# GpSimd's bias adds and slice splits in a one-core transformer kernel, placed elsewhere

### What does this kernel compute?

```python
h = L0_tok_ref(x, ...)                         # embedding, attention one, relu FFN, global layer norms
h = h + L0_attn_ref(_layernorm(h), ...)        # attention two, causal, softmax over the queries
h = h + L0_ffn_ref(_layernorm(h), ...)         # gated FFN, the weights of which are merged for each row
...
W2m = W2 + jnp.einsum('be,edf->bdf', g, tv_W2) # g: the gates of 8 task vectors, one set per row of the batch
b2m = b2 + g @ tv_b2
res = x + (relu(x @ W1m.T + b1m) @ W2m.T + b2m)
return (res - mu) * rsqrt(var + LN_EPS) * lng + lnb
```

### What does the change do?

The adds of the last bias row become a stage of GpSimd's pipeline of attention two. Of the adds of the second biases ten stay ahead of the last stage and six go into its turns; VectorE now waits for one row's adds at a time. Six of the eight slices are split in the turns in which attention two drains, where before two came ahead of attention two and four within it. The scaled shift `nm1` on VectorE, one operation of two elements per partition, becomes two operations of one element. One GpSimd square root (`root(0)`) goes ahead of a split.

```diff
@@ -1034,8 +1034,10 @@
             def shift_h(b, u):
                 after(dve, rstd1_ready, b + 1)
                 after(dve, n_ready, b - 1)
-                dve.scalar_tensor_tensor(nm1[:, u, :], mv1[:, u, :, 0], -1.0, rs1[:, u, :],
-                                         mult, mult).then_inc(shift1_ready, 1)
+                for k in range(2):
+                    ins = dve.tensor_scalar(nm1[:, u, k:k + 1], mv1[:, u, k, 0:1], rs1[:, u, k:k + 1], -1.0,
+                                            mult, mult)
+                ins.then_inc(shift1_ready, 1)
 
             def add_hn(b, u):
                 after(dve, n_ready, b + 1)
@@ -1148,9 +1150,8 @@
 
 
             def residual_d(b, u):
-                if isinstance(b, int) and b == 0:
-                    dve.wait_ge(mb_ready, NB)
-                    dve.wait_ge(hlb_ready, NB)
+                dve.wait_ge(mb_ready, b + 1)
+                dve.wait_ge(hlb_ready, b + 1)
                 after(dve, out_ready, b + 1)
                 dve.tensor_tensor(r_s[:, u, :], bank[6 + u][:, 0:T], x13[:, b, :], add).then_inc(res_ready, 1)
 
@@ -1232,8 +1233,8 @@
                                        ALU.subtract).then_inc(lo_pool, 1)
 
             split_x(0, 0)
+            root(0)
             split_x(1, 1)
-            root(0)
             pipeline(pool, [(split_hidden, 2), (skip(2, split_x), 0)], NCH)
             def split_tv2(k):
                 pool.wait_ge(tv2_rounded, k + 1)
@@ -1242,13 +1243,12 @@
 
             split_tv2(0)
             split_tv2(1)
+            pool.wait_ge(bparts_dve, 2)
             root(1)
-            split_tv2(2)
-            split_tv2(3)
-
-            def split_more(b, u):
-                if isinstance(b, int) and b in (1, 3, 5, 7):
-                    split_tv2(4 + b // 2)
+
+            def split_more(i):
+                if NB <= i < NB + 6:
+                    split_tv2(2 + i - NB)
 
             def rstd_h(b, u):
                 held_until(pool, aggr1_ready, b + 1)
@@ -1264,25 +1264,29 @@
                 after(pool, m_ready, b - 1)
                 pool.tensor_tensor(rs2[:, u, :], ve2[:, u, :], nhalf[:, 0:2], ALU.pow).then_inc(rstd2_ready, 1)
 
+            twice = lambda t: t.rearrange("p (k d) -> p k d", k=2)
+
+            def add_bias_row(b, u):
+                after(pool, m_ready, b + 1)
+                pool.tensor_tensor(twice(res2[:, b, :]), twice(res2[:, b, :]),
+                                   lng[:, 1, :].unsqueeze(1).to_broadcast([P, 2, D]), ALU.add).then_inc(hlb_ready, 1)
+
             def keep_m(b, u):
                 after(pool, m_ready, b + 1)
                 pool.tensor_copy(x13[:, b, :], x13_s[:, u, :]).then_inc(m_kept, 1)
 
-            pipeline(pool, [(rstd_h2, 7), (keep_m, 8), (rstd_h, 0), (split_more, 0)], NB)
-
-
-            pool.wait_ge(bparts_dve, 2)
-            pool.wait_ge(h2_ready, NB)
-            pool.wait_ge(m_ready, NB)
-            twice = lambda t: t.rearrange("p (k d) -> p k d", k=2)
-            with pool.Fori(0, NB) as b:
-                pool.tensor_tensor(twice(res2[:, b, :]), twice(res2[:, b, :]),
-                                   lng[:, 1, :].unsqueeze(1).to_broadcast([P, 2, D]), ALU.add).then_inc(hlb_ready, 1)
+            pipeline(pool, [(rstd_h2, 7), (keep_m, 8), (rstd_h, 0), (add_bias_row, 9)], NB, in_tail=split_more)
+
+
             pool.wait_ge(m_kept, NB)
             pool.wait_ge(biases_ready, 5)
-            with pool.Fori(0, NB) as b:
+
+            def add_second_bias(b):
                 pool.tensor_tensor(twice(x13[:, b, :]), twice(x13[:, b, :]),
                                    b2m[:, b, :].unsqueeze(1).to_broadcast([P, 2, D]), ALU.add).then_inc(mb_ready, 1)
+
+            for b in range(10):
+                add_second_bias(b)
 
 
             def split_d(b, u):
@@ -1300,7 +1304,11 @@
                 after(pool, o_ready, b - 1)
                 pool.tensor_tensor(rs1[:, u, :], ve1[:, u, :], nhalf[:, 0:2], ALU.pow).then_inc(rstd3_ready, 1)
 
-            pipeline(pool, [(split_d, 0), (rstd_d, 3)], NB, unroll=4)
+            def second_bias_later(b, u):
+                if 10 + b < NB:
+                    add_second_bias(10 + b)
+
+            pipeline(pool, [(split_d, 0), (rstd_d, 3), (second_bias_later, 1)], NB)
 
 
 def kernel(**inputs):
```

### What did one profiled run look like?

How to read it: one execution, slowest core, us unless ns; L and a number is a source line. 1 busy time by engine, 2 the same in 40 slices (tenths; PEclk the granted TensorE clock), 3 DMA queues, 4 the chain that set the end, 5 groups by cost and what they waited for, 6 DMA issues and landing times. The chain is left out here.

```text
span 299.2 us, 6138 instructions
## 1 busy us (share of the span) xinstructions
PE 268.3 (90%) x1814; PEld 242.2 (81%) x1814; DVE 237.8 (79%) x723; ACT 162.5 (54%) x451; POOL 167.1 (56%) x240
## 2 busy tenths in 40 slices
PE   5999999978999996178889999989899899999991
PEld 4899999966777774057779998979899899999990
DVE  1898888966668867457899999877769729999985
ACT  2165555662646537347789998544000287777640
POOL 1532236113766746564455554236969676888762
PEclk9999999997999999659999999999979999999997
DMA  7994000000000000000000000000000001111111
GB/s 214 375 432 181 2 1 2 1 0 2 0 0 1 2 2 0 0 0 2 1 2 1 1 3 1 3 1 0 2 2 0 0 2 35 38 36 37 37 55 53
DMA packets 6559, 11.44 MB, mean 38 GB/s; under 512 B 504, under 2 KB 5240, under 8 KB 6144
## 3 DMA queue, kind: packets, MB, share of 16 engines
q1 hardware_dynamic: 6528, 11.06, 10.4%
HBM read 8.96 MB, written 2.10 MB: 37 GB/s over the span
## 5 line engine op out<-in xcount | busy, mean ns | idle before, releaser
L848 ACT ACTIVATE z_all<-bank,b1m 128x256 f32<-128x256 f32 x64 | 25.1, 476 | 18.4 <-PE bank L707 18.4
L1192 POOL TENSOR_SCALAR onehot<-z_all,res 128x256 fp32r<-128x256 int32 x16 | 14.8, 928 | 32.7 <-PE bank L465 26.6
L717 PE MATMUL bank<-w2m,z_all 128*128 128x128 f32 x256 | 31.0, 275 | 0.0
L1231 POOL TENSOR_TENSOR hid_lo<-hid_act,hid_hi 128x512 fp32r<-128x512 f32 x16 | 20.7, 1299 | 17.5 <-ACT hid_hi L772 16.5
L717 PEld LDWEIGHTS bank<-w2m,z_all 128*128 128x128 f32 x256 | 29.9, 192 | 0.0
L1176 DVE SCALAR_TENSOR_TENSOR prob<-qk_s,rs,res 128x128 f32<-128x128 f32 x32 | 25.4, 833 | 1.2 <-DVE qk_s L1167 0.7
L1293 POOL TENSOR_TENSOR x_lo<-w1m,x_hi 128x512 fp32r<-128x512 f32 x16 | 21.0, 1312 | 0.0
L705 PE MATMUL bank<-w_hi,x_hi 128*128 128x256 f32 x64 | 19.6, 306 | 0.9 <-DVE w2m L1119 0.8
L984 DVE TENSOR_SCALAR hid_hi<-bank,nbvec 128x512 fp32r<-128x512 f32 x16 | 12.0, 747 | 10.3 <-PE bank L545 9.4
L746 ACT ACTIVATE probT<-bank 128x512 f32<-128x512 f32 x16 | 9.6, 597 | 19.4 <-PE bank L483 19.4
L841 ACT ACTIVATE w_hi<-mT 128x256 fp32r<-128x256 f32 x16 | 6.9, 431 | 23.5 <-DVE w2m L1119 21.7
(11 more groups left out here) (228 smaller groups left out, 933.4 us busy)
## 6 DMA issues: line engine op xcount, KB each, us to landing
tv<-in_tv_W SPq DMA_DIRECT2D x2, 2048.0 KB, 16.5
out<-prob SPq DMA_DIRECT2D x16, 128.0 KB, 1.8
z_all<-in_x SPq DMA_DIRECT2D x1, 1024.0 KB, 8.2
later_in<-in_later SPq DMA_DIRECT2D x1, 647.0 KB
z_all<-in_x SPq DMA_DIRECT2D x2, 256.0 KB, 4.8
z_all<-in_x SPq DMA_DIRECT2D x1, 512.0 KB, 6.2
res<-in_ffn SPq DMA_DIRECT2D x1, 512.0 KB, 9.0
res<-in_tables SPq DMA_DIRECT2D x1, 261.5 KB, 2.8
```

The lines of the kernel that those rows point to most:

```text
L717: mm = pe.matmul(o_b[u][:, k * P:(k + 1) * P], hid2[:, u, f, k * P:(k + 1) * P], w2m[:, b, f, :], start=(f == 0), stop=(f == FCH - 1))
L848: act.activation(hid2[:, u, f, :], bank[2 * u + f // 2][:, f % 2 * T:(f % 2 + 1) * T], ACT.Relu, bias=b1m[:, f, b:b + 1]).then_inc(relu2_a ...
L1231: pool.tensor_tensor(hid_lo[:, f, :], hid_act[:, k, :], hid_hi[:, f, :].bitcast(F32), ALU.subtract).then_inc(lo_pool, 1)
```

### What were the times without the change?

| what | us |
|---|---|
| median of 3 runs | 302.64 |
| the profiled execution, its own time | 300.99 |
| its span in the profile | 299.2 |
| PE busy, DVE busy, POOL busy | 268.3, 237.8, 167.1 |
| turn of attention two on DVE (the maxima at 152.87 and 156.76) | 3.89 |
| DVE's negation of the maxima (L1058) at 148.93, at 153.81 | 1.14, 0.15 |
| GpSimd's loop of 16 last-bias-row adds (L1279), from 206.38 | 12.04 |
| DVE's last merge add ends, PE's first product of the last stage starts | 237.59, 237.64 |
| turn of the last stage on PE (its chain groups at 256.13 and 259.59) | 3.46 |

### What was expected?

VectorE was taken to pace attention two, a loop through GpSimd the last stage. 302.6 - 3.3 + 2.7 + 1.0 + 2.0 + 2.2 gave about 307, put at 306.0 us; range 300.0 to 309.5, 8 times in 10.

### What happened to the run time?

The kernel now needs 2.0% more time.

With the change the kernel takes 307.57 us (median of 4 runs, 306.97 to 309.85), beside 302.52 before (median of 4 runs, 301.32 to 303.06): a ratio of 1.0197, 95% interval 1.0157 to 1.0236, so it is slower, and whether by 2% the interval leaves open. The profiled executions took 306.97 and 300.99 us, and their spans are 305.2 and 299.2 us.

A forecast was written before the change was run, and what follows sets the result against it.

The forecast's parts named there:

- GpSimd's loops behind attention two are not on the path: Behind attention two: GpSimd's second-bias loop ends at 232.45 us, VectorE's merge adds at 237.59; emptying GpSimd there buys almost nothing.
- GpSimd operations hold some VectorE operations beside them: Attention two: beside a slice split the shift took 1.21 us, not 0.15, the negation 1.07, not 0.15; a third stall cost 0.99.
- 3.3 us gained in attention two by the splits taken out: Attention two: without splits there the VectorE stalls go, and with about 0.3 us less at its entrance, some 3.3 us gained.
- the 1.0 us for the two-part shift: Attention two, VectorE: the second shift operation adds some 0.07 us a turn, about 1.0 us lost.
- 2.7 us lost to the adds in the settled turns: Attention two: the bias add holds VectorE's normalization from 158.35 until 158.73, 0.38 us a turn, 2.7 over seven turns.
- 2.0 us lost in the drain: Drain of attention two: six splits of 1.26 us beside the adds may hold back the scaled values; 2.0 us taken.
- 2.2 us lost in the last stage: Last stage: second-bias adds of 0.70 us, three or so at full price in GpSimd's loop, also holding VectorE; about 2.2 us.
- VectorE may reorder its waits around the adds: VectorE around the bias adds: the reason given for a likeliest case of 306.0 us where the sum was about 307.

### Why was the prediction right in its direction, and which sizes it missed?

The main cause of the 5 us lost is the drain of attention two, the turns behind the last variance of its first norm. There GpSimd now runs a bias add (0.72 us) and a slice split (1.26 us) one right after the other, and VectorE's scaling of the values, which TensorE waits for, is held by them. The scaling is two instructions; in the worst turn the first ended only with the add and the second only with the split, and both took 1.97 us instead of 0.48. The drain went from 25.43 to 31.21 us. With the six splits alone taken out of it, it took 26.62 us and the kernel 301.86; with the adds alone taken out of all turns of attention two, 27.66 and 302.07; the kernel before, measured beside these two, took 301.75.

The forecast was 306.0 us, slower with a chance of 0.62; 307.57 was measured, inside its range. That its sum of about 307 came still nearer is luck: it was too low by 3.8 us in the drain and by 1.1 in the merges behind it, and too high by 2.4 ahead of the drain and by 1.1 in the last stage. Point by point:

- **That GpSimd's loops behind attention two are not on the path: right.** Without them GpSimd idles 13.18 us, and the stretch up to the last stage's first product did not shorten (31.63 before, 32.76 after); VectorE's last merge add ends it in both. Off the path is not harmless, though: in another order the same adds held VectorE there for 10.72 us, as told next.
- **That GpSimd operations hold some VectorE operations beside them: right, and shown directly.** With all row adds and the six splits put behind the drain, GpSimd's adds ran without a gap and VectorE's cast of the gates took 10.72 us; a single wait that opened a gap of 1.35 us brought it to 0.28, and the kernel from 310.67 to 301.93 us. The Trainium skill, page "SBUF — State Buffer", section "Who interferes with whom", states that VectorE and GpSimd share one pair of SBUF ports, which one instruction takes as a lock while the other fully blocks, and counts casts and `tensor_scalar` among the operations that can take it; by that rule the trace agrees in the drain, where the scaling, two `tensor_scalar` instructions, took 1.97 us against 0.48, and each of the two ended within 0.1 us of the end of one GpSimd operation.
- **3.3 us gained in attention two by the splits taken out: about right,** if the 1.0 us for the two-part shift is counted against it. From the start of the second global norm's root to the last variance of the first row norm, the kernel before takes 60.50 us, and the three kernels with no row adds in attention two 58.39, 58.82 and 57.90: 2.1 us less, shift included, against 2.3 forecast. The shift alone was priced too high: two operations took 0.33 us where one took 0.16, but in those three kernels, where it is all that changed in a settled turn, the turn took 3.98 to 3.99 us against 3.95, which is 0.04 and not 0.07.
- **2.7 us lost to the adds in the settled turns: too large.** In the three kernels with the adds in these turns a turn took 4.11 us, in the three without 3.98 to 3.99: 0.13 a turn, 0.9 us over seven, against 0.38 and 2.7. The forecast let the normalization begin only when the add had ended; in fact its first instruction, held, ended 0.08 us behind the add, and the normalization took 0.75 us instead of 0.60.
- **2.0 us lost in the drain: this is the step that failed by size.** The operation was the right one (the scaled values), but the drain lost 5.8 us; the 2.0 was taken without a sum. The scaling's two instructions meet an add and a split in direct sequence, and an instruction beside either is held by it: five scalings lost 5.6 us so, 1.5 where the adds stood alone and 4.1 where the splits did. The length of the drain grew by more than its parts: by 1.2 us with the adds alone, by 2.2 with the splits alone, and by 5.8 with both. Of the 2.4 us above the sum, 1.3 fall behind the last scaling: TensorE, having waited 1.63 us for it, then ran 4 us at a granted clock of 0.57, most of it at 1.2 GHz, which neither kernel with one kind alone showed. The other 1.0 was not isolated.
- **2.2 us lost in the last stage: too large.** With all second biases ahead of the stage it took 61.48 us, against 62.61: 1.1 us for six adds of some 0.73 us. Part of them fell into GpSimd's waits: it idled 3.41 us right behind the first.
- **That VectorE may reorder its waits around the adds: nothing of it shows.** In the rows read here a held operation delayed what stood behind it on VectorE: four merge adds stood behind the cast of 10.72 us and then ran in one go.
- **Not foreseen at all: some 0.8 us gained far ahead of attention two.** It is the earlier root. The two timelines below are of the first global norm, before and after.

```profile
67.12 1.26 POOL L1224 TENSOR_TENSOR x_lo<-x,x_hi 128x512 fp32r<-128x512 f32 x1 [1.90 <-ACT x_hi L757]
...
67.41 0.99 DVE L951 SCALAR_TENSOR_TENSOR gstat<-gstat 128x1 f32<-128x1 f32 x1
...
69.11 0.59 POOL L1219 TENSOR_TENSOR gstat<-gstat,nhalf 128x1 f32<-128x1 f32 x1 [0.73 <-DVE gstat L955]
```

```profile
67.08 0.22 DVE L951 SCALAR_TENSOR_TENSOR gstat<-gstat 128x1 f32<-128x1 f32 x1
...
68.01 0.59 POOL L1220 TENSOR_TENSOR gstat<-gstat,nhalf 128x1 f32<-128x1 f32 x1 [3.13 <-DVE gstat L955]
68.56 1.28 POOL L1225 TENSOR_TENSOR x_lo<-x,x_hi 128x512 fp32r<-128x512 f32 x1
```

With the root first, GpSimd waits for it and starts no split beside the statistics, and VectorE's operation on one element a partition takes 0.22 instead of 0.99 us; the root starts 1.10 us earlier. Of this 0.33 is a lead that this execution had before (the statistics of one row start at 63.20 instead of 63.53), so 0.77 is the root's. At the second global norm the whole lead is still 1.06 us. This was read from the two traces; the root alone was not run.

What stays open: 1.1 us in the merges between drain and last stage. The granted clock of that stretch was 0.95 before and 0.90 after, and 0.95 and 31.84 us with the splits alone put behind the drain, but 0.90 and 33.22 us with the adds alone put behind it; so this part goes with the clock, and what sets the clock there was not isolated.

### What carries over to other kernels?

Work that moves to an idle engine is priced by what it holds elsewhere: list the operations of the other engine that run beside it, and see in the trace which of them end only when it does. A step of two instructions that runs beside two such pieces in direct sequence can be held once by each, and what each piece costs alone (1.2 and 2.2 us here) need not add up to what both cost (5.8), so the place where they meet is priced by itself. Another place for one of them, or a gap, can undo the loss: taking either piece out of the drain did, and a gap of 1.35 us gave back 8.7 us where adds in a row held a cast. None of the orders tried here was faster than the kernel before. An engine that is off the path and full of short operations in a row is not harmless.

### What did the runs show that was not expected?

With the row adds and the splits put behind the drain, one VectorE cast of 128x256 was held for 10.72 us by some sixteen GpSimd adds in a row, one every 0.69 us (219.45 to 230.02), not by one of them. The Trainium skill, page "SBUF — State Buffer", section "Summary: rules for kernel authors", says that the second one to issue fully blocks until the first finishes; by that the cast would have waited for one add, some 0.7 us, and here the measurement decides. It is not so every time: in the same execution a VectorE copy of 8x2048 that started at 208.86, amid splits in a row, took 2.28 us (1.21 in the kernel after, where GpSimd idled), and the split that started at 210.03 took 2.25 instead of 1.27. By these durations VectorE got in between two GpSimd operations there, and GpSimd waited. In the drain, too, each instruction of a scaling was held by one GpSimd operation only. What decides this was not tried.
